# Order of scatters, count clearing, weight splits and low parts in a two-layer graph network kernel

**Profiler page.** How to read it: one execution, slowest core, us unless ns; L and a number is a source line. 1 busy time by engine, 2 the same in 40 slices (tenths; PEclk the granted TensorE clock), 3 DMA queues, 4 the chain that set the end, 5 groups by cost and what they waited for, 6 DMA issues and landing times.

```text
span 810.7 us, 10591 instructions
## 1 busy us (share of the span) xinstructions
PE 762.1 (94%) x3744; PEld 659.7 (81%) x3744; DVE 377.4 (47%) x789; ACT 297.0 (37%) x464; POOL 421.5 (52%) x273
## 2 busy tenths in 40 slices
PE   7999999997979997896799999999999999999995
PEld 5999999995667785685688888888888888888874
DVE  6389995444368833521323232323232323222975
ACT  5273333332358833331333333323223333323422
POOL 4048877784547737512544444444444444435841
PEclk8999999998989999897899999999999999999998
DMA  8965445554200152731333333333323333334312
GB/s 328 407 213 140 131 132 156 130 130 136 53 1 1 16 194 78 270 145 53 107 103 105 103 103 103 103 103 102 93 94 100 101 103 104 103 104 130 118 38 78
DMA packets 34327, 97.58 MB, mean 120 GB/s; under 512 B 12086, under 2 KB 12087, under 8 KB 33782
## 3 DMA queue, kind: packets, MB, share of 16 engines
q1 hardware_dynamic: 24336, 92.42, 33.2%
q0 software_dynamic: 9616, 4.61, 4.1%
q10 hardware_dynamic: 342, 0.13, 0.1%
HBM read 89.59 MB, written 7.55 MB: 120 GB/s over the span
## 4 chain that ended last, share of the span: by engine, by line
PE 59%; POOL 15%; issue 10%; DMA 8%; DVE 4%; ACT 2%; SPq 0%; ACTq 0%; POOLq 0%; DVEq 0%
PE bank L1152 16%; PE bank L1153 15%; PE bank L1154 15%; POOL count_table L518 6%; PE bank L1382 4%; PE bank L1379 4%; DMA raw<-weights 4%; POOL w_lo L465 3%; DMA count_table<-found,place_at 3%; POOL late_table L506 3%; POOL mask_table L494 3%; PE bank L1210 2%; PE bank L1224 1%; DVE w_lo L836 1%; DMA mask_late<-late_table 1%
## 5 line engine op out<-in xcount | busy, mean ns | idle before, releaser
L465 POOL TENSOR_TENSOR w_lo<-raw,w_hi 128x1024 fp32r<-128x1024 f32 x92 | 230.7, 2510 | 248.3 <-ACT w_hi L610 181.7
L610 ACT ACTIVATE w_hi<-raw 128x1024 fp32r<-128x1024 f32 x104 | 110.0, 1058 | 215.6 <-PE bank L1154 200.6
L1154 PE MATMUL bank<-w_hi,mean_lo 128*128 128x512 f32 x384 | 150.6, 392 | 0.0
L1153 PE MATMUL bank<-w_lo,mean_hi 128*128 128x512 f32 x384 | 150.5, 392 | 0.0
L1152 PE MATMUL bank<-w_hi,mean_hi 128*128 128x512 f32 x384 | 149.4, 389 | 0.8 <-DVE mean_lo L1100 0.8
L1097 DVE TENSOR_TENSOR bank<-bank,rcount 128x384 f32<-128x384 f32 x64 | 36.2, 566 | 196.3 <-PE bank L1382 196.0
L518 POOL DMA_INDIRECT count_table<-found,place_at x51 | 89.9, 1764 | 36.1 <-DMA count_table<-found,place_at 21.8
L1154 PEld LDWEIGHTS bank<-w_hi,mean_lo 128*128 128x128 f32 x384 | 72.0, 188 | 15.2
L1152 PEld LDWEIGHTS bank<-w_hi,mean_hi 128*128 128x128 f32 x384 | 72.2, 188 | 14.8 <-DVE mean_lo L1100 1.2
L1153 PEld LDWEIGHTS bank<-w_lo,mean_hi 128*128 128x128 f32 x384 | 72.0, 188 | 13.9
L836 DVE TENSOR_TENSOR w_lo<-raw,w_hi 128x1024 fp32r<-128x1024 f32 x49 | 60.5, 1235 | 29.3 <-ACT w_hi L610 16.8
(11 more groups left out here) (186 smaller groups left out, 1414.2 us busy)
## 6 DMA issues: line engine op xcount, KB each, us to landing
raw<-weights SPq DMA_DIRECT2D x144, 512.0 KB, 3.3
count_table<-nothing SPq DMA_DIRECT2D x8, 576.0 KB, 17.9
a_hi<-count_table SPq DMA_DIRECT2D x1, 4608.0 KB, 14.7
keys_b<-key_row POOLq DMA_DIRECT2D x1, 1728.0 KB, 16.9
xt_raw<-x_t SPq DMA_DIRECT2D x4, 384.0 KB, 7.5
keys_a<-key_row POOLq DMA_DIRECT2D x1, 1536.0 KB, 10.7
x<-x_nat SPq DMA_DIRECT2D x1, 1536.0 KB, 6.5
out_dram<-result SPq DMA_DIRECT2D x6, 256.0 KB, 2.0
```

The source lines that it names most:

```text
L465: g.tensor_tensor(w_lo[:, s], raw[:, s], w_hi[:, s], ALU.subtract).then_inc(lo_split, 1)
L610: a.activation(w_hi[:, s], raw[:, s], ACT.Copy).then_inc(hi_split, 1)
L1153: mm(dst, l_hi, r_lo, start=False, stop=False)
L1154: return mm(dst, l_lo, r_hi, start=False, stop=stop)
```

**Old kernel.**

| what | value |
|---|---|
| median of 3 runs | 810.95 us (808.8 to 813.49) |
| profiled execution | 812.5 us, span 810.7 us |
| mean granted TensorE clock | 0.967 |
| TensorE busy | 762.1 us (94%) |
| VectorE, ScalarE, GpSimd busy | 377.4, 297.0, 421.5 us |
| low parts on GpSimd | 92, mean 2510 ns |
| low parts on VectorE by the common helper | 49, mean 1235 ns |
| count scatters | 51, mean 1764 ns on GpSimd |

**Computes.**

```python
# layer 0: attention with a mask built from 6528 edges (6 products of 1024 x 1024, then the output product)
q = x @ wq.T + bq;  k = x @ wk.T + bk;  v = x @ wv.T + bv
q2, k2, v2 = q @ wiq.T + biq, k @ wik.T + bik, v @ wiv.T + biv      # 16 heads of 64
mask = full(-inf); mask[src, dst] = w[edge_type - 1]; (diagonal w[3] where empty)
attn = softmax(q2 k2^T * scale + mask); a = (attn v2) @ wo.T + bo
x = layernorm(x + a)
# layer 1: 8 relations; each averages over its own edges
out = x @ root + bias
for r in range(8):
    sums = segment_sum(x[src] * (edge_type == r), dst); cnt = segment_sum(edge_type == r, dst)
    out = out + (sums / maximum(cnt, 1)) @ weight[r]
z = concat([out, x]) @ w_gate + b_gate
x = layernorm(x + tanh(out) * z + x * (1 - z))
```

**Change tried.**

- SyncE clears the mask table first, and each of the eight clears of the count table is issued behind the load of one weight unit (units 8 to 15).
- In GpSimd's first loop of 26 rounds the count scatters begin in round 10. Twelve counts, where there were four, are sent between the mask's read-back and the heads; eight are left for the end of the heads. VectorE finds the count places one group later.
- The splits and low parts of WO's units 0 to 3 move from ahead of the heads into them, at steps 7, 11, 15 and 19.
- The low parts of WO 4 to 7, root 0, 1 and 4 go from GpSimd to VectorE, and that of root 2 from VectorE to GpSimd. GpSimd's first inverse deviation no longer stands behind a low part.
- ScalarE splits root 4 to 7 ahead of all count copies. TensorE sums the counts behind other tiles (COUNTS_AFTER).

```diff
-ALONE = 4
-BEHIND_UNITS = 2
+COUNT_FROM = 10
+ALONE = 12
+COUNTS_AFTER = {(4, 1): 1, (4, 2): 1, (5, 0): 1, (5, 1): 2, (5, 2): 1, (6, 0): 2}
+WO_STEPS = (7, 11, 15, 19)
 # SyncE
             load(RING, 0)
+            sp.dma_start(mask_image, absent[:, :]).then_inc(mask_cleared, 16)
+            load(RING + 1, 1)
             sp.dma_start(late_image, absent[:, :]).then_inc(late_cleared, 16)
-            sp.dma_start(mask_image, absent[:, :]).then_inc(mask_cleared, 16)
-            for r in range(R):
-                if r % 3 == 0:
-                    load(RING + 1 + r // 3, 1 + r // 3)
-                sp.dma_start(count_image[:, r * PAIRS:(r + 1) * PAIRS], nothing[:, :]).then_inc(count_cleared, 16)
-            with sp.Fori(2, U_WO // RING + 1) as i:
+            load(RING + 2, 2)
+            load(RING + 3, 3)
+            with sp.Fori(0, R // RING) as i:
+                for j in range(RING):
+                    sp.wait_ge(lo_split, i * RING + (RING + j + 1))
+                    sp.dma_start(raw[...], weights[bass.ds(i * RING + (2 * RING + j), 1)]...)
+                    sp.dma_start(count_image[...], nothing[:, :]).then_inc(count_cleared, 16)
+            with sp.Fori(4, U_WO // RING + 1) as i:
 # GpSimd
                 send_mask(c)
                 if LATE + c < EC:
                     send_late(LATE + c)
-                send_count(c)
+                if c >= COUNT_FROM:
+                    send_count(c - COUNT_FROM)
...
-            for c in range(LATE, LATE + ALONE):
+            for c in range(LATE - COUNT_FROM, LATE - COUNT_FROM + ALONE):
                 send_count(c)
...
-            pool.wait_ge(lo_split, U_WO + RING)
-            for j in range(RING):
-                send_count(counted_to + j)
-                split_lo(U_WO + RING + j, j)
-            for c in range(counted_to + RING, EC):
+            for c in range(counted_to, EC):
                 send_count(c)
...
-            split_lo(U_ROOT, 0)
             inv_std(0)
-            split_lo(U_ROOT + 1, 1)
+            pool.wait_ge(lo_split, U_ROOT + 2)
+            split_lo(U_ROOT + 2, 2)
             inv_std(1)
-            pool.wait_ge(lo_split, U_ROOT + 3)
-            split_lo(U_ROOT + 3, 3)
             inv_std(2)
-            with pool.Fori(U_ROOT // RING + 1, UNITS // RING - 1) as i:
+            pool.wait_ge(lo_split, U_ROOT + RING + 1)
+            for j in range(1, RING):
+                split_lo(U_ROOT + RING + j, j)
+            with pool.Fori(U_REL // RING, UNITS // RING - 1) as i:
 # ScalarE
-            for j in range(RING - 1):
-                split_unit(U_WO + j)
             take_v(2)
-            split_unit(U_WO + RING - 1)
             for g in range(TURN, PAIRED + TAKE):
+                if g in WO_STEPS:
+                    split_unit(U_WO + WO_STEPS.index(g))
...
             apply_norm(0, slice(0, D), x1, x1_made)
             split_unit(U_ROOT + 1)
+            split_unit(U_ROOT + 2)
             take_x1t(0)
-            split_unit(U_ROOT + 2)
+            split_unit(U_ROOT + 3)
             apply_norm(1, slice(D, 2 * D), x1, x1_made)
-            split_unit(U_ROOT + 3)
             take_x1t(1)
             apply_norm(2, slice(2 * D, 3 * D), x1, x1_made)
             take_x1t(2)
+            for u in range(U_ROOT + RING, U_REL):
+                split_unit(u)
             a.activation(x1h_hi[:, :], x1[:, :], ACT.Copy).then_inc(x1h_hi_made, 1)
-            for u in range(U_ROOT + RING, U_REL - 1):
-                split_unit(u)
-                for r in range(3 * (u - U_ROOT - RING), min(3 * (u - U_ROOT - RING) + 3, R)):
-                    take_counts(r)
+            for r in range(R):
+                take_counts(r)
 # VectorE
-            for j in range(RING - 1):
-                next_lo(U_WO + j)
             take_v_lo(2)
-            next_lo(U_WO + RING - 1)
             for g in range(TURN, PAIRED + TAKE):
+                if g - 1 in WO_STEPS:
+                    next_lo(U_WO + WO_STEPS.index(g - 1))
...
+            for j in range(RING):
+                next_lo(U_WO + RING + j)
             v.wait_ge(xres_loaded, 16)
...
+            next_lo(U_ROOT)
...
                 if t == 1:
+                    next_lo(U_ROOT + 1)
                     take_x1t_lo(0)
-                    next_lo(U_ROOT + 2)
-            for t in range(1, NT):
-                take_x1t_lo(t)
+                    next_lo(U_ROOT + 3)
+            take_x1t_lo(1)
+            take_x1t_lo(2)
+            next_lo(U_ROOT + RING)
 # TensorE, root units 4 to 6
-                    for _ in range(2 if k == KT - 2 and t == 0 else 1):
-                        if counted_of < R:
-                            count(counted_of, False)
-                            counted_of += 1
+                    for _ in range(COUNTS_AFTER.get((k, t), 0)):
+                        if counted_of == 0:
+                            pe.wait_ge(a_loaded, 16)
+                        count(counted_of, False)
+                        counted_of += 1
```

More of the change, by code:

```diff
@@ L406, in _ @@
             load(RING, 0)
+            sp.dma_start(mask_image, absent[:, :]).then_inc(mask_cleared, 16)
+            load(RING + 1, 1)
             sp.dma_start(late_image, absent[:, :]).then_inc(late_cleared, 16)
-            sp.dma_start(mask_image, absent[:, :]).then_inc(mask_cleared, 16)
-            for r in range(R):
-                if r % 3 == 0:
-                    load(RING + 1 + r // 3, 1 + r // 3)
-                sp.dma_start(count_image[:, r * PAIRS:(r + 1) * PAIRS], nothing[:, :]).then_inc(count_cleared, 16)
-            with sp.Fori(2, U_WO // RING + 1) as i:
+            load(RING + 2, 2)
[3 more added lines that the diff above has]
+                    sp.wait_ge(lo_split, i * RING + (RING + j + 1))
+                    sp.dma_start(raw[:, j * UNIT:(j + 1) * UNIT],
+                                 weights[bass.ds(i * RING + (2 * RING + j), 1)]
+                                 .rearrange("a p n -> (a p) n")).then_inc(raw_loaded[j], 16)
+                    sp.dma_start(count_image[:, bass.ds(i * (RING * PAIRS) + j * PAIRS, PAIRS)],
+                                 nothing[:, :]).then_inc(count_cleared, 16)
+            with sp.Fori(4, U_WO // RING + 1) as i:
                 for j in range(RING):
@@ L531, in _ @@
             pool.dma_start(mask_late[:, :], late_image).then_inc(mask_loaded, 16)
-            for c in range(LATE, LATE + ALONE):
+            for c in range(LATE - COUNT_FROM, LATE - COUNT_FROM + ALONE):
                 send_count(c)
-            counted_to = LATE + ALONE
+            counted_to = LATE - COUNT_FROM + ALONE
             for g_ in range(PAIRED):
@@ L775, in _ @@
                     take_counts(R + r)
-            for u in range(U_REL - 1, U_REL + RING - 1):
+            for u in range(U_REL, U_REL + RING - 1):
                 split_unit(u)
@@ L926, in _ @@
                 finds += [(C_PAIR, pair_row, C_PAIR, EARLY_GROUPS[n], mask_placed),
[L927 to L930, removed]
+                          (C_PAIR, pair_row, C_PAIR, LATE_GROUPS[n], late_placed)]
+                if n > 0:
+                    finds.append((C_PLACE, key_row_of, C_KEY, COUNT_GROUPS[n - 1], count_placed))
+            for n in range(len(EARLY_GROUPS) - 1, len(COUNT_GROUPS)):
+                finds.append((C_PLACE, key_row_of, C_KEY, COUNT_GROUPS[n], count_placed))
+            asked = []
             for u in range(U_V2):
@@ L941, in _ @@
                     if row is pair_row:
-                        v.wait_ge(pairs_made, i // 3 * 2 + i % 3 + 1)
+                        asked.append(group)
+                        v.wait_ge(pairs_made, len(asked))
                     find_group(k, row, key, group, sum(c1 - c0 for _, _, _, (c0, c1), _ in finds[:i]), placed)
@@ L1364, in _ @@
                         last.then_inc(unit_done, 1)
-                    if counted_of == 0:
-                        pe.wait_ge(a_loaded, 16)
-                    for _ in range(2 if k == KT - 2 and t == 0 else 1):
-                        if counted_of < R:
-                            count(counted_of, False)
-                            counted_of += 1
+                    for _ in range(COUNTS_AFTER.get((k, t), 0)):
[3 more added lines that the diff above has]
+                        counted_of += 1
             def sum_edges(k, at, with_lo):
```

**Predicted.** TensorE was taken to bound the kernel, kept busy except in three places. Mask 8, WO's low parts 3 less 1, and WO 4 to 7 with root 20 sum to 30 us off, or 781; predicted 782 us, range 774 to 795.

**Outcome.** The kernel now needs 2.6% less time.

| kernel | median | ratio to the kernel before, 95% interval |
|---|---|---|
| before | 809.88 us (4 runs) | |
| changed | 789.83 us (786.36 to 790.29, 4 runs) | 0.9735 [0.9711, 0.976] |

The change takes 20 us off. The profiled execution took 790.13 us, with a span of 788.4 us and a mean granted clock of 0.982 (0.967 before). The profiled execution of the kernel before took 812.5 us, 2.6 above its median, so differences between the two traces are some 2 us larger than the 20 us. TensorE's busy time fell from 762.1 to 751.7 us with the same number of matmuls, because fewer of them ran at a lower clock. One thing is missing in the list of the change: the low part of root 3, too, went from GpSimd to VectorE, so that GpSimd makes 85 low parts instead of 92.

The account below looks back on a forecast made before the run.

Parts of the forecast that it names:

- an earlier mask: Ahead of the heads: tables home over 7 us earlier end TensorE's 5.64 us wait for the first logits; 8 us with clock.
- moving WO's first low parts into the heads: Before V2's last part: ends TensorE's 3.15 us wait, giving back 3 us and costing perhaps 1 us in the heads.
- the stretch from WO 4 to the relations: WO 4 to 7 and root: 56 us of work where 81.7 were taken; with 6 us left over, 20 us come off.
- 52 us on TensorE's work from WO's fifth unit on: WO 4 to 7 and root: eleven units make 45.5 us, x1's turns and eight counts some 6.5, before the branch's 4.1.
- The remainder of 6 us: WO 4 to root: 6 us left for the first norm's chain and the second norm.
- The second norm: In root: its inverse deviation now stands behind the low part of root 2; shares the 6 us left for both norms.
- The way to the other side: Mask to heads: twelve counts hold up first probabilities over 25 us, later counts delay root; 816 us; slower by over 0.5%: 0.02.
- the 7 us of the forecast: At the mask: ten rounds without a count bring the tables home earlier, so VectorE sets the mask 7 us earlier.

**Why the prediction was right in direction and 8 us too low.**

The prediction was 782 us, some 30 us less than the kernel before; 789.83 us were measured, 20 less. Its range, 774 to 795 us, holds the time. It put 8 us on an earlier mask, 3 less 1 on moving WO's first low parts into the heads, and 20 on the stretch from WO 4 to the relations.

**The main cause of the measured outcome** is the late half of the change, from WO 4 on: the low parts of WO 4 to 7 and of root 0, 1, 3 and 4 on VectorE and no longer on GpSimd, root 4 to 7 split ahead of the count copies, and the counts summed behind other tiles. The kernel with the late half alone, and everything ahead of WO 4 as before, took 789.99 us, against 789.83 with the whole change. The forecast for this stretch was 20 us; from the split of WO 4 to the first matmul of the relations it took 66.9 us instead of 85.8, 18.8 less (21.5 less with the late half alone). About half of that, 9.2 us, is TensorE's busy time, 56.8 us instead of 65.9 for the same matmuls, at a clock of 1.00 instead of 0.88; the other half is waits that are gone. The prediction had this in its sum: at 0.23 us a matmul it put 52 us on TensorE's work from WO's fifth unit on, and the trace shows 52.75. Two things carry it, and each was put back alone:

- ScalarE splits root 4 to 7 ahead of the count copies. In the kernel before it waited for TensorE's counts before it split root 5 and 6, and TensorE waited for those units. With that order put back (and four of the eight counts summed one tile earlier) the kernel took 801.84 us, 12.0 more, with two waits of 4.0 us on w_lo.
- The low parts of WO 4 to 7 are on VectorE and not between count scatters on GpSimd. Put back, the kernel took 802.7 us, 12.9 more. One low part takes 1224 ns on VectorE and 2404 on GpSimd (medians). The page "GPSIMD Engine Reference" of the Trainium skill says in "Engine selection" that GpSimd is about twice as slow for elementwise work on two inputs; the trace agrees, with 1.96. But the longer instruction is only a part, some 5 us for four units (4 x 1.18): the scatters between the low parts and the inverse deviation behind them were put back with it, and the runs don't part these.

The two add up to more than the 20 us that the half gains, so they are not independent. One reason is in the trace: with WO's low parts back on GpSimd the last count scatter went out at 329.9 us, and TensorE waited 5.97 us for the first norm, where it waited 3.14 us in the kernel before. In both profiled runs 4.3 us of the loss are busy time of TensorE at a lower clock (0.93).

The remainder of 6 us, left for the two norms, came out in size: TensorE waits 2.86 and 1.63 us for x1 and 1.60 for its low part, 6.1 in all. In part that is luck. The prediction gave these waits to the norms' own chains, but 2.6 of the 2.86 us come from the count scatters ahead of the first norm, as is shown below. The second norm is as forecast: its variance was ready at 323.4 us, but its inverse deviation stood behind the low part of root 2 until 330.2.

**The step that failed** is the one that let the mask's 8 us stand as time won, and with it the 3 us from moving WO's low parts into the heads. The mask did what was forecast: it was started 7.4 us earlier, and the second part of V2 was taken 7.8 us earlier, the last one 8.9. But TensorE keeps this time only if the probabilities are there, and the twelve counts between mask and heads, which the sum puts at nothing, run one behind another. In the chain of waits of the changed kernel from 172 to 240 us, 82.3% of the time is the landing of count scatters:

```profile
172.03 6.03 DMA count_table<-found,place_at
178.06 0.27 issue
178.33 4.43 DMA count_table<-found,place_at
```

Each scatter waits for the one before it to land. The first two had the mask's read-back beside them; the later ones took 2.9 to 3.9 us. The last of the twelve began only at 216.26 us, and the first probabilities were scaled behind it. After that every pair of heads has a count scatter of its own, which again waits for the one before it (GpSimd's timeline of the changed kernel):

```profile
216.26 1.55 POOL L527 DMA_INDIRECT count_table<-found,place_at  x1 [1.73 <-DMA count_table<-found,place_at]
217.28 1.73 POOL L549 TENSOR_SCALAR prob<-prob,sm 128x384 f32<-128x384 f32 x2
...
223.06 1.60 POOL L527 DMA_INDIRECT count_table<-found,place_at  x1 [0.78 <-DMA count_table<-found,place_at]
224.13 1.71 POOL L549 TENSOR_SCALAR prob<-prob,sm 128x384 f32<-128x384 f32 x2
```

So the pairs came only 3.3 to 3.8 us apart, and TensorE's longest wait, 3.24 us up to 225.89 us, ended with the third of them. In the kernel before, with four such counts, they were scaled from 205.8 us on, well before TensorE wanted them. Now TensorE waited 5.9 us for them in three waits, at a clock of 0.75 from 222 to 240 us, and of the 8.9 us only 2.8 were left when WO 4 was split. With eight of the twelve left out (part of the edges is then missing from the counts) the waits on prob were gone, the clock in these 18 us was 1.00, and the kernel took 781.58 us. It shows that the counts stood in the way; that it comes so close to the 782 of the forecast proves no more, since this kernel does less work.

The last 2.8 us went at the first norm: at the relations the changed kernel is only 0.2 us ahead of the one with the late half alone (370.62 and 370.86 us). The norm's inverse deviation stands behind the last counts on GpSimd (timeline of the changed kernel):

```profile
320.41 1.56 POOL L527 DMA_INDIRECT count_table<-found,place_at  x1 [1.75 <-DMA count_table<-found,place_at]
321.41 1.17 POOL L559 TENSOR_TENSOR rstd<-vare,nhalf 128x1 f32<-128x1 f32 x1
```

VectorE had the variance ready at 319.3 us. TensorE waited 2.86 us for the tile; with the last eight counts left out it waited 0.24 us, and the relations began 2.5 us earlier. With the late half alone the last count was sent at 315.5 us, and TensorE's wait was 0.23 us too.

The way to the other side that the prediction named, twelve counts that hold up the first probabilities, is thus what happened, but as 5.9 us of waits and not as 25. It was priced as a remote case and left out of the likeliest one, where the twelve counts stand at nothing. The kernel before has the figures for a first sum: its chain holds single count scatters of 3.10 and 3.76 us, so twelve take 37 to 45 us, and from a mask read back at 176 us (183.1 less the 7 us of the forecast) they end between 213 and 221 us. With the mask 8 us earlier the first probabilities could have been scaled near 198 us. This sum says that they are late by 15 us and more; it does not say how much of that TensorE feels.

**WO's first parts inside the heads** were to give 3 us and cost 1. The wait of 3.15 us on v_lo is gone, but the probabilities were late by then, so nothing was won. With the splits ahead of the heads again the kernel even took 785.15 us, 4.7 less. That is no proof against the move: in that profiled run the mask was read back 7.6 us earlier (163.0 us against 170.6) before any instruction that differs, and the first probabilities were scaled 6.5 us earlier. In four kernels with the same program up to WO 4 the split of WO 4 came 86.1 to 86.4 us behind the first probabilities, wherever these lay between 214.6 and 217.7 us, so that lead alone covers the gain of the profiled run (5.3 us of its span); why the scatters were ahead is open. Of the two kernels with the early mask in which TensorE did not wait for probabilities, the one with WO's parts inside the heads (and eight counts fewer) split WO 4 3.9 us earlier, at 294.3 us against 298.2. So the 3 less 1 us may well be there once the counts are out of the way; no run shows them with all counts sent.

**What to carry to other kernels.**

Time won on the busiest engine arrives at the next engine it depends on, so check that engine's work in the same stretch before the gain is counted: here GpSimd's serial scatters ate nearly all of the 9 us that TensorE had won, while 19 us came from engines that no longer waited for each other in order, half of it as a higher clock. Where an engine's queue mixes long waits (copies of sums, scatters that must land) with short work that the busiest engine wants, the short work goes first. Work moved out of one wait must be placed with its own duration in a sum: twelve chained transfers have a length, whatever idle time they are put in.

**What the runs showed of the hardware.**

A count scatter of 128 elements costs GpSimd about 1.59 us of its own (median), but between the mask and the heads the next one in the chain followed only after 2.9 to 3.9 us, and after 6.03 and 4.43 us where the mask's two read-backs of 576 KB ran beside it. The page "DMA: Bandwidth & Descriptors" of the Trainium skill puts a fixed cost of some 2.0 us on a transfer from GpSimd, most of it the receipt of the write, in "Anatomy of one DMA". The trace agrees that it is mostly a fixed cost: a scatter moves 512 bytes in 2.9 us or more, and the read-back of 576 KB took 5.9 us. But 2.9 us is more than the 2.0, and the measured time is what counted here; which share of it is the receipt, no run shows.

Kernels with the same program up to the last part of V2 did not have the same trace: the mask's read-back was issued between 167.3 and 170.6 us in five profiled runs and at 163.0 us in a sixth. What sets this spread of the scatters was not tried.

Short waits of TensorE cost more than their length. The windows from the split of WO 4 to the first matmul of the relations, of the kernel before, the changed kernel and the one with root's order put back:

```profile
306.52:392.30 85.78, 65.94 (x265) 52.45 (x263) 30.33 (x39) 28.63 (x33) 38.23 (x23) 0.88 0.37 129
303.68:370.62 66.94, 56.77 (x264) 46.63 (x263) 38.54 (x46) 28.80 (x33) 23.11 (x17) 1.00 0.49 173
302.24:379.54 77.30, 61.02 (x264) 49.52 (x262) 36.74 (x46) 28.34 (x33) 20.45 (x16) 0.93 0.40 143
```

With root's order put back, TensorE is idle 6.1 us longer (two waits of 4.0 us more, shorter ones elsewhere) and busy 4.3 us longer with the same matmuls, since the clock fell from 1.00 to 0.93. Right behind the second of the waits the granted clock was 0.50, the lower of the two levels (1.2 GHz):

```profile
368.02:371.00 2.98, 2.98 (x7) 2.40 (x8) 0.00 (x0) 0.00 (x0) 0.00 (x0) 0.50 0.51 176
```
